# One image a period to the store queue, shorter shifted copies, and a reordered prologue in a two-stage convolution and attention kernel

### Which function is being tuned?

```python
def _L0_conv_ref(x, ...):                        # x is group-normalised
    f = relu(einsum('nchw,oc->nohw', x, cw) + conv_b)          # 256 -> 64 channels
    g = relu(einsum('nc,oc->no', x.mean((2, 3)), cw) + conv_b)
    K_img = g[:, :, None] * wk + conv_kernel_b; K_dom = K_img.mean(0)   # 25 taps from g
    gk = relu(k0 * K_img + k1 * K_dom + k_b)                   # the same with 9 taps -> gk2
    y1 = depthwise 5x5 of f with gk;  y2 = depthwise 3x3, dilation 2, of f with gk2
    return einsum('nchw,oc->nohw', concat(y1 + b1, y2 + b2), fuse_w) + fuse_b
def _L1_conv_ref(x, ...):                        # halo attention in blocks of 8x8
    attn = softmax(where(mask, -finfo.max, sim)) # mask is true on all real pixels
    return (attn @ v) @ Wout_w.T + Wout_b
x = x + _L0_conv_ref(_gn(x), ...)
return x + _L1_conv_ref(_gn(x), ...)
```

### Which lines change?

Six edits. The copies leave out the first and last row of a span, which GpSimd zeroes once (`edge_rows`). Outer and inner rows are stored apart for images 0 to 4 only, a whole image eight periods later for 5 to 11. In the prologue `variance(k - 1)` comes ahead of the statistics of batch k, the last batch's statistics are split otherwise between VectorE and ScalarE, and the attention matrix, the g product and the batch's group sums change places on TensorE; image 0's first weights are made in another order. In the last period the group product of images 12 and 13, and its variance, stand behind `fuse(14)`.

```diff
-RUN = SPAN - 2
+RUN = H // 2 * PITCH - 2
+SPLIT = 5
@@ SyncE
-                    rows = fc[4 * part_ + q:128:NG, n % RING * PLANE:n % RING * PLANE + RUN]
+                    at0 = n % RING * PLANE + PITCH
+                    rows = fc[4 * part_ + q:128:NG, at0:at0 + RUN]
-                    o = h % GRING * GSET + q * SPAN
+                    o = h % GRING * GSET + q * SPAN + PITCH
+            def whole(n):
+                sp.wait_ge(s_inner, n + 1)
+                store_rows(n, 0, H)
             for n in range(1, N):
                 copies(2 * n)
                 copies(2 * n + 1)
-                if n >= 3:
+                if n >= 3 and n - 3 < SPLIT:
                     outer(n - 3)
-                for b, images in enumerate(CHAINS):
-                    if n - images[-1] in (5, 6):
-                        for m in images[2 * (n - images[-1] - 5):][:2]:
-                            inner(m)
-            for n in range(N - 3, N):
+                if n >= 8:
+                    (inner if n - 8 < SPLIT else whole)(n - 8)
+            late = CHAINS[EARLY][0]
+            for n in CHAINS[EARLY]:
                 outer(n)
-            for m in (*range(CHAINS[2][0], N - 2), N - 1, N - 2):
+            for m in CHAINS[EARLY - 1]:
+                whole(m)
+            outer(N - 2)
+            for m in CHAINS[EARLY]:
                 inner(m)
+            outer(N - 1)
+            inner(N - 1)
+            inner(N - 2)
@@ GpSimd
+            def edge_rows(b0, b1):
+                spans = gs[0:KP, b0 * GSET:b1 * GSET].rearrange("p (i f) -> p i f", f=SPAN)
+                pool.memset(spans[:, :, 0:PITCH], 0.0).then_inc(s_edge, 1)
+                pool.memset(spans[:, :, SPAN - PITCH:SPAN], 0.0).then_inc(s_edge, 1)
+            edge_rows(0, 2)
...
             weights(1)
+            pool.wait_ge(s_atm, 1)
+            edge_rows(2, 3)
@@ ScalarE, last batch (the copy into at moves behind store_first(0))
-            x_sums(13)
+            x_sum(13, 0)
             store_f(1, 2)
+            x_sum(14, 0)
             x_sum(15, 0)
@@ VectorE
             for k in range(BATCHES):
-                x_stats(BATCH * k, (0, 1))
                 if k:
                     variance(k - 1)
-                x_stats(BATCH * k + 2, (0, 1))
+                x_stats(BATCH * k, (0, 1))
+                if k == BATCHES - 1:
+                    x_stats(N - 3, (1,))
                 if k:
                     pixel_means(k - 1)
+                x_stats(BATCH * k + 2, (0, 1) if k < BATCHES - 1 else (1,))
...
-                if n == N - 2:
-                    group_variance(EARLY)
                 if n == N - 1:
                     inner_vectors(EARLY)
                 residual(n)
                 if n == N - 2:
+                    group_variance(EARLY)
                     block_sums(n)
                     merge(n + 1)
@@ TensorE
             f_early(2, 1)
+            f_early(2, 2)
             groups(3)
-            f_early(2, 2)
             f_early(2, 3)
+            pe.wait_ge(s_attw, 32)
+            attention_matrix(0)
             pe.wait_ge(s_gm, BATCHES)
...
-            shifts(3)
...
-            pe.wait_ge(s_attw, 32)
-            attention_matrix(0)
+            shifts(3)
             attention_matrix(1).then_inc(s_atm, 1)
...
+                    fuse(n - 1)
                     if n == N - 1:
-                        pe.wait_ge(s_y, 2 * (N - 1))
                         group_product(EARLY)
-                    fuse(n - 1)
```

More of the change, by code:

```diff
@@ L137, in build @@
         s_zero = sem("pads_zeroed")
+        s_edge = sem("edge_rows_zeroed")
         s_gin = sem("channel_stats_ready")
@@ L303, in _ @@
                 copies(2 * n + 1)
-                if n >= 3:
+                if n >= 3 and n - 3 < SPLIT:
                     outer(n - 3)
-                for b, images in enumerate(CHAINS):
-                    if n - images[-1] in (5, 6):
-                        for m in images[2 * (n - images[-1] - 5):][:2]:
-                            inner(m)
-            for n in range(N - 3, N):
+                if n >= 8:
+                    (inner if n - 8 < SPLIT else whole)(n - 8)
+            late = CHAINS[EARLY][0]
+            for n in CHAINS[EARLY]:
                 outer(n)
-            for m in (*range(CHAINS[2][0], N - 2), N - 1, N - 2):
+            for m in CHAINS[EARLY - 1]:
+                whole(m)
+            outer(N - 2)
+            for m in CHAINS[EARLY]:
                 inner(m)
-            sp.wait_ge(s_store, 16 * 3 * N)
+            outer(N - 1)
+            inner(N - 1)
+            inner(N - 2)
+            sp.wait_ge(s_store, 16 * (N + 2 * (SPLIT + N - late)))
         @block.gpsimd
@@ L462, in _ @@
             f_bias(0)
-            store_f(0, 0)
-            store_f(0, 1)
+            for j in range(3):
+                store_f(0, j)
             x_sums(9)
+            store_f(0, 3)
             x_sum(11, 0)
-            store_f(0, 2)
-            store_f(0, 3)
             f_bias(1)
@@ L478, in _ @@
                 store_f(2, j)
-            act.wait_ge(s_atm, 1)
-            act.activation(at[:, :], pf[:, HW:HW + NC2 * C], ACT.Copy).then_inc(s_at, 1)
             f_bias(BATCHES - 1)
@@ L516, in _ @@
                 if n == 0:
+                    act.wait_ge(s_atm, 1)
+                    act.activation(at[:, :], pf[:, HW:HW + NC2 * C], ACT.Copy).then_inc(s_at, 1)
                     late_f(0)
@@ L543, in squares @@
             def squares(k):
[L544 to L547, removed]
+                if k < BATCHES - 1:
+                    parts_ = ((mv[:, BATCH * k:BATCH * k + 3:2, :, :], 0, 4),)
+                else:
+                    parts_ = ((mv[:, BATCH * k:BATCH * k + 1, :, :], 0, 2), (mv[:, BATCH * k + 1:BATCH * k + 3, 1:2, :], 2, 4))
+                for m, a, b in parts_:
+                    s = sq[:, 4 * k + a:4 * k + b].rearrange("p (j c) -> p j c", c=m.shape[2])
+                    ins = dve.tensor_tensor(s, m[:, :, :, 0], m[:, :, :, 0], ALU.mult)
+                link(ins)
+                for m, a, b in parts_:
+                    s = sq[:, 4 * k + a:4 * k + b].rearrange("p (j c) -> p j c", c=m.shape[2])
+                    dve.tensor_tensor(m[:, :, :, 1], m[:, :, :, 1], s, ALU.add)
             def last_square(k):
@@ L607, in _ @@
             vs, ds = channel_values(v0), channel_values(da)
+            dve.reduce_sum(gsum[0:KP, :], gr[0:KP, :].rearrange("p (g n) -> p g n", g=NG), AX.X)
             dve.tensor_tensor(vs[:, 0], table(awq, 0), g_of(0, 0), ALU.mult)
[L609 to L613, removed]
+            link(dve.tensor_tensor(vs[:, 1], table(awq, 1), g_of(0, 1), ALU.mult))
+            dve.tensor_tensor(ds[:, 0], table(cwq, 0), per_group(gsum[0:KP, 0:4]), ALU.mult)
+            link(dve.tensor_tensor(vs[:, 0], vs[:, 0], table(dtq, 0), ALU.add))
+            link(dve.tensor_tensor(vs[:, 0], vs[:, 0], ds[:, 0], ALU.add))
+            for j0, j1 in ((0, 1), (1, PASSES)):
+                dve.scalar_tensor_tensor(out=diagonals(0, j0, j1), in0=spread(v0, 0, j0, j1), scalar=0.0,
+                                         in1=eyes(j0, j1), op0=ALU.max, op1=ALU.mult).then_inc(s_wd0, 1)
+            link(dve.tensor_tensor(ds[:, 1], table(cwq, 1), per_group(gsum[0:KP, 4:8]), ALU.mult))
             for s in range(2):
@@ L617, in _ @@
             dve.wait_ge(s_gall, 1)
[L618 to L621, removed]
+            link(dve.tensor_tensor(vs[:, 1], vs[:, 1], ds[:, 1], ALU.add))
+            dve.scalar_tensor_tensor(out=diagonals(1, 0, PASSES), in0=spread(v0, 1, 0, PASSES), scalar=0.0,
+                                     in1=eyes(0, PASSES), op0=ALU.max, op1=ALU.mult).then_inc(s_wd0, 1)
             def residual(n):
@@ L801, in taps @@
                     pe.wait_ge(s_wd, h - 1)
+                if h in (0, 2):
+                    pe.wait_ge(s_edge, 2 + h)
                 for j in range(PASSES):
```

### What does the profiler show before the change?

How to read it: one execution, slowest core, us unless ns; L and a number is a source line. 1 busy time by engine, 2 the same in 40 slices (tenths; PEclk the granted TensorE clock), 3 DMA queues, 4 the chain that set the end, 5 groups by cost and what they waited for, 6 DMA issues and landing times.

```text
span 244.0 us, 3508 instructions
## 1 busy us (share of the span) xinstructions
PE 200.5 (82%) x1116; PEld 71.9 (29%) x1116; DVE 139.6 (57%) x338; ACT 135.0 (55%) x228; POOL 90.6 (37%) x195
## 2 busy tenths in 40 slices
PE   0001998899999999999999999799999959999430
PEld 0001332344233332333333332142432313344130
DVE  0498867714055685456955865335666741478841
ACT  0477599932119559195594595407486480366810
POOL 1004042245242231322646742081846313229530
PEclk9999999799999999999999999659999985899965
DMA  6999999964787999689999999995899999912298
GB/s 246 414 409 409 408 409 410 311 173 96 162 180 151 213 246 237 128 208 216 235 242 221 309 233 297 242 216 151 184 313 217 316 214 237 255 45 87 77 378 319
DMA packets 30802, 59.85 MB, mean 245 GB/s; under 512 B 3264, under 2 KB 12224, under 8 KB 30784
## 3 DMA queue, kind: packets, MB, share of 16 engines
q1 hardware_dynamic: 30400, 59.34, 84.3%
q10 hardware_dynamic: 384, 0.29, 0.5%
HBM read 17.85 MB, written 16.78 MB: 142 GB/s over the span
## 4 chain that ended last, share of the span: by engine, by line
PE 70%; DMA 8%; SPq 7%; ACT 4%; DVE 3%; issue 3%; POOL 2%; DVEq 0%; ACTq 0%
PE py L793 35%; PE pf L822 25%; DMA xs<-x_dram 8%; SPq L256 7%; PE py L739 4%; ACT junk L508 4%; PE pf L739 3%; PE py L839 2%; DVE gs L537 1%; PE py L831 1%; POOL gs L335 1%; DVE xs L248 1%; POOL chain L415 0%; POOL y L342 0%; DVE xs L627 0%
## 5 line engine op out<-in xcount | busy, mean ns | idle before, releaser
L793 PE MATMUL py<-gs,wd 80*32 80x512 f32 x768 | 91.4, 620 | 5.7 <-issue 5.2
L508 ACT ACTIVATE junk<-xs,nwb 128x1024 bf16<-128x1024 f32 x63 | 72.4, 1150 | 3.4 <-DVE xs L627 0.9
L822 PE MATMUL pf<-y,fw 128*128 128x512 f32 x128 | 64.1, 647 | 0.0
L627 DVE SCALAR_TENSOR_TENSOR xs<-pf,cst,xs 128x512 f32<-128x512 f32 x64 | 48.1, 751 | 24.9 <-PE pf L822 20.2
L488 ACT ACTIVATE y<-py,cst 128x512 f32<-128x512 f32 x32 | 20.3, 684 | 67.1 <-PE pf L822 64.6
L360 POOL TENSOR_TENSOR wd<-vals,cst 80x384 f32<-80x384 f32 x30 | 25.4, 846 | 83.1 <-PE py L793 83.1
L793 PEld LDWEIGHTS py<-gs,wd 80*32 80x32 f32 x768 | 23.9, 111 | 68.6 <-issue 68.3
L636 DVE SCALAR_TENSOR_TENSOR y<-py,cst,y 128x512 f32<-128x512 f32 x32 | 22.6, 746 | 36.9 <-PE py L793 36.9
L822 PEld LDWEIGHTS pf<-y,fw 128*128 128x128 f32 x128 | 25.0, 206 | 33.6 <-issue 33.6
L537 DVE BATCH_NORM_STATS2 gs<-xs 128x6 f32<-128x512 f32 x40 | 24.9, 682 | 13.6 <-DMA xs<-x_dram 13.4
L435 ACT ACTIVATE wd<-xs 128x1024 bf16<-128x1024 f32 x24 | 25.1, 1046 | 4.1 <-DMA xs<-x_dram 4.1
(11 more groups left out here) (78 smaller groups left out, 91.7 us busy)
## 6 DMA issues: line engine op xcount, KB each, us to landing
gs<-fc SPq DMA_DIRECT2D x128, 190.6 KB, 3.9
xs<-x_dram SPq DMA_DIRECT2D x15, 1024.0 KB, 18.7
out_dram<-xs SPq DMA_DIRECT2D x32, 256.0 KB, 4.0
out_dram<-xs SPq DMA_DIRECT2D x16, 512.0 KB, 4.8
xs<-x_dram SPq DMA_DIRECT2D x2, 512.0 KB, 17.6
gs<-wkv_dram SPq DMA_DIRECT2D x1, 256.0 KB, 16.1
gs<-wout_t_dram SPq DMA_DIRECT2D x1, 256.0 KB, 15.5
fw<-fusion_dram SPq DMA_DIRECT2D x1, 256.0 KB, 11.0
```

The source lines that it names most:

```text
L508: act.activation(junk[:, :], x1(n, c), func, scale=scale, bias=bias[:, c:c + 1], accum_out=acc[:, n, c, e:e + 1]).then_inc(s_stat, 1)
L627: dve.scalar_tensor_tensor(out=rows[:, t], in0=image(pf[:, bank * HALF:(bank + 1) * HALF]), scalar=fb[:, c:c + 1], in1=rows[:, t], op0=ALU ...
L793: mm = pe.matmul(py[n % 2][quad(q), s * HALF:(s + 1) * HALF], wd[0:KP, w0:w0 + QUAD], rows, start=(j == 0), stop=(j == PASSES - 1))
L822: pe.matmul(pf[:, bank * HALF:(bank + 1) * HALF], fw[:, t * C + 128 * c:t * C + 128 * (c + 1)], y[:, t * HALF:(t + 1) * HALF], start=True, ...
```

### How long did it take before?

| | |
|---|---|
| time, median of 2 runs | 245.48 us (245.46 to 245.5) |
| profiled execution: its time / its span | 245.8 / 244.0 us |
| mean granted TensorE clock | 0.929 |
| busy PE / DVE / ACT / POOL | 200.5 / 139.6 / 135.0 / 90.6 us |
| chain that ended last | PE 70%, DMA 8%, SPq 7%, ACT 4% |
| taps / fusion in all | 91.4 / 64.1 us |
| shifted copies | 128 DMAs of 190.6 KB, 3.9 us to landing |
| second wait for copies in the chain | at 196.90, 2.47 us |

### What happened to the run time?

Faster: a run takes 5.7% less time than it did.

| | before | after |
|---|---|---|
| time, median | 245.19 us (243.55 to 245.82, 10 runs) | 231.46 us (229.61 to 235.9, 11 runs) |
| ratio | | 0.9427, 95% interval 0.9392 to 0.9462 |
| the same again, in another session | 243.8 us | 229.62 us, ratio 0.9419 (0.9365 to 0.9474) |

The account below looks back on a forecast made before the run. It took TensorE to bound the kernel behind the prologue, except for two waits caused by DMA. 245.5 - 14.5 (waits) - 2.5 (prologue) + 2.5 (end) = 231 us, 8 in 10 between 226.5 and 236.5.

Parts of the forecast that it names:

- two waits and the slow matmuls behind them: Taps in the ninth period and near 197 us: both waits for shifted copies and the slow matmuls following go, -14.5 us.
- the prologue: Third batch's products: variance first frees them about 3 us earlier, ScalarE's stores stay in the way; -2.5 us to first taps.
- the end: After the taps: GpSimd's inner additions come some 4 us later, delaying stores; +3.3 less 0.6 us of TensorE wait, +2.5.
- The prediction's bad case: Middle of the kernel: copies alone keep DMA full, both waits stay, only the longer tail is left; about 248 us.
- The 0.6 us that the move saves on TensorE: Last period: moving the group product of images 12 and 13 behind a fusion saves TensorE 0.6 us of wait.

### Why was the prediction right, and where its terms were off?

It named 231 us, 226.5 to 236.5; measured were 231.46 and, in a second session, 229.62. Its three terms were -14.5 us for two waits and the slow matmuls behind them, -2.5 for the prologue and +2.5 for the end.

**The main cause.** The kernel was faster because TensorE no longer waits for shifted copies ahead of the taps of images 10 and 14. (The prediction called the first place the ninth period; counted from image 0, it lies between the periods of images 9 and 10.) Before, these waits took 2.38 and 2.47 us, and behind each the taps took 4.81 and 5.35 us instead of 2.71 and the fusions 6.32 and 5.71 instead of 3.53. The second place before, and the end of the last-but-one fusion, from the chain of waits:

```profile
196.90 2.47 issue
199.36 5.35 PE py L793 x24
...
205.25 5.71 PE pf L822 x8
...
217.83 3.54 PE pf L822 x8
```

That the wait is for copies is read from the queue: the copies for these taps stood behind four stores, the four of the first half were issued from 146.37 to 151.15 us, and a copy took 3.6 to 5.0 us to land; the taps started at 154.26.

```profile
142.59 3.68 SPq L283 DMA_DIRECT2D out_dram<-xs  x4
146.37 8.07 SPq L279 DMA_DIRECT2D gs<-fc  x8
```

From the first taps to the end of the last-but-one fusion the time fell from 164.2 to 147.8 us, of which the two waits make 4.85 and the slow matmuls behind them 10.1 (taps 2.1 and 2.6, fusions 2.8 and 2.2, group products 0.4): 15.0 us; the prediction's term was 14.5. The other 1.5 us are a third wait of 0.39, about 0.6 for the moved group product and the pause ahead of it, and small pieces. Putting back the old store order and the long copies together brought both waits back (2.45 and 2.59 us) and 15.5 us with them in the profiled execution, and by the times of its two shorter executions some 13 to 14.

**Which edit did it.** The prediction credited both edits at once, and the runs say more: each is enough alone. With the old stores and short copies DMA was busy 0.97 to 0.99 of the bunched periods, and one wait of 0.21 us was left; with the new stores and long copies it was busy 0.93, and two halves of taps took 0.12 us too long once. By these shares the load was only just above what a period holds. The prediction's bad case, copies that fill DMA by themselves, did not come: spreading the stores was enough. (Its 248 us for that case leave out its own -2.5 of the prologue; with it the sum is 245.5.)

**The prologue: the sum came out by luck.** The term was -2.5, measured -2.7 up to the first taps (57.16 to 54.43). But with the old prologue put back the taps started at 55.85, only 1.4 us later. The other 1.3 came from a clock dip in the profile before, where a batch's products took 5.35 us; in the same order of work without the dip they took 3.65. The prediction said that the variance ahead of the next statistics frees these products about 3 us earlier and that ScalarE's stores take back 0.5; they started 2.1 us earlier (42.36 instead of 44.46), and the last eight of them, at 48.27, only behind a store of ScalarE. So the mechanism was the one named, the order is worth about half the term, and the dip in the row it started from filled the rest. In the times nothing of it shows: with the old prologue put back the median was 231.06 us, between the 229.62 and the 231.46 of the change.

**The end: right.** From the last-but-one fusion to the end of the span the time rose from 22.6 to 25.6 us; foreseen were +3.3. The mechanism was the one named: GpSimd's additions to images 8 to 13 started 3.1 us after that fusion instead of 1.1 us ahead of it, so DMA stood at 0.20 busy for 7 us and then ran full, at 397 GB/s to 216 us and 335 on the mean of the rest. Behind those additions stood images 8 to 11, stored whole after the loop, and most of the parts of 12 to 15. It takes both edits: with the group product back in its old place the end took 21.8 us and the kernel 227.8; with only the old store order back it took 23.1. The 0.6 us that the move saves on TensorE was sized right, and it bought a loss of 3.8. (The prediction's own sums are slightly off here: 226 + 19.5 + 2 is 247.5 and not 247.3, and 3.3 less 0.6 is 2.7 and not 2.5.) The Trainium skill's "DMA: Bandwidth & Descriptors", section "Where 436 GB/s comes from", gives about 358 for transfers between HBM and SBUF on one core's share; the trace has 397 here, so the measurement decides.

**The sum.** In the two profiles the stretches give -2.7, -16.5 and +3.0, together -16.2 us, against the -14.5 foreseen. The medians fell by 13.7 and 14.2, since the profile before is of one of the longest executions; 1.3 us of that is the dip in its prologue, the rest was not traced.

**The clock.** The slow matmuls behind the waits are the larger half of the gain: 10.1 of 15.0 us. The granted clock was 0.57 on the mean in the stretch behind the first wait (154 to 166 us), so for most of it at the lower level, 1.2 GHz, and 1.00, which is 2.4 GHz, in the stretch of unbroken matmuls ahead of it (139 to 149 us).

```profile
154.00:166.00 12.00, 11.74 (x38) 4.25 (x42) 3.70 (x11) 1.51 (x4) 4.91 (x11) 0.57 0.94 219
```

The Trainium skill's "TensorE: Matmul & The Clock Gate", section "HAM oscillation — how this bites in real kernels", describes a kernel whose matmuls start at the lower clock after each wait for DMA; the trace agrees for both waits of 2.4 us, and not for the one of 0.39.

**What stays open.** Why one execution has such a dip in the prologue's products or in the first taps, and another of the same kernel none, was not tried; it spreads the times of one kernel over some 6 us. Before the change it was seen in the products at 44 us; with the new prologue in the products at 38 us, in the first taps at 54 to 56 us, in both, or not at all. The products at 38 us were slow in the two profiled executions where TensorE had waited 2.52 and 2.79 us for ScalarE ahead of them, and at full pace behind 1.86 to 2.07 us; ahead of the first taps the pause was 0.43 us with the dip and without. The new prologue may bring the dips on: of 32 executions of kernels with it, 12 took 3.5 us or more above the shortest of their kernel; of the 26 of the kernel before and the 4 with only the old prologue put back, none took over 2.6. Four are too few to settle whether the new prologue is worth its 1.4 us. Nor was it tried to keep the spread stores and the short copies with the group product in its old place and images 8 to 11 stored in two parts.

### What carries over to other kernels?

A wait that a profile shows beside a DMA share of 0.97 or more may hang on a small excess: look for what can be left out of the transfers or moved to another period, and try each alone, as here either was enough. Count the slow matmuls behind a wait with the wait; here they cost twice as much. Before a gain is credited to an order of work, see at which clock the rows ran that it is measured against. Before a step is moved behind another to save a wait of half a microsecond, follow who is queued behind it: here GpSimd's additions, and behind them seven images' worth of stores.

### What did the runs show of the hardware that was not expected?

A bunch of transfers at a DMA share of 0.97 to 0.99 cost TensorE nothing but 0.21 us in one kernel (286 to 288 GB/s), and waits of 2.4 us in another with copies an eighth longer (273 to 276 GB/s): the share alone does not tell the two apart. Behind waits of 2.38 and 2.47 us the matmuls ran at about half pace, while behind one of 0.39 us (before, at 187.38) a half of taps took 2.78 us and a fusion 3.63, the full pace. And the same first taps, behind the same pause of 0.43 us, took 2.78 us in one execution of the changed kernel and 5.35 in another.
